# One counted threshold fewer in a top-k search, and the first convolutions spread more densely behind it

**Trace summary.** One profiled execution on the slowest core, in us unless ns is written; L12 is line 12 of the kernel. 1 busy time (PEld: TensorE's weight loads), 2 busy tenths in 40 slices (PEclk: granted clock), 3 DMA queues, 4 the chain that ended last, 5 costly groups with the idle time before them and its releaser, 6 DMA issues.

```text
span 847.0 us, 12010 instructions
## 1 busy us (share of the span) xinstructions
PE 667.6 (79%) x3034; PEld 501.8 (59%) x3034; DVE 520.5 (61%) x1671; ACT 271.5 (32%) x599; POOL 432.0 (51%) x449
## 2 busy tenths in 40 slices
PE   2579896555199886788788747999999999999950
PEld 1345553333187764566666636888888888888730
DVE  3887884999868777777777441643543534534422
ACT  1113343889023220233434402332332332322200
POOL 1377887101022220266666650677676676676752
PEclk9998999968599997899999867999999999999965
DMA  7135655446837864355543525899999999999578
GB/s 267 59 113 171 206 190 210 145 146 255 280 124 293 293 228 170 124 184 162 205 156 120 190 86 197 219 261 242 238 248 241 240 263 225 246 255 240 75 176 240
DMA packets 94692, 169.08 MB, mean 200 GB/s; under 512 B 10944, under 2 KB 60032, under 8 KB 94656
## 3 DMA queue, kind: packets, MB, share of 16 engines
q1 hardware_dynamic: 70368, 137.05, 47.6%
q0 software_dynamic: 23424, 30.70, 19.7%
q10 hardware_dynamic: 864, 0.93, 0.3%
HBM read 94.30 MB, written 74.33 MB: 199 GB/s over the span
## 4 chain that ended last, share of the span: by engine, by line
PE 51%; DVE 20%; issue 9%; DMA 7%; POOL 4%; ACT 2%; another core or an unknown queue 2%; DVEq 1%; SPq 1%; POOLq 0%
PE psum L1005 13%; PE psum L1018 6%; PE psum L1009 6%; PE psum L787 5%; PE psum L1023 4%; PE psum L993 4%; PE psum L859 3%; POOL xs_rows L683 3%; DVE hh L1481 2%; PE psum L945 2%; PE psum L934 2%; DVE qT L1432 2%; DMA Z<-in_woutT 2%; DVE stats L1292 1%
## 5 line engine op out<-in xcount | busy, mean ns | idle before, releaser
L720 POOL DMA_INDIRECT acc<-hh,toki x128 | 198.7, 1552 | 101.1 <-DVE hh L1793 59.9
L1793 DVE TENSOR_SCALAR hh<-psum,wtok 128x256 f32<-128x256 f32 x128 | 56.0, 480 | 155.8 <-DMA acc<-hh,toki 93.7
L683 POOL DMA_INDIRECT xs_rows<-Z,slot x96 | 96.5, 1005 | 60.8 <-DVE slot L1673 34.7
L1005 PE MATMUL psum<-qT,Z 128*128 128x256 f32 x512 | 122.5, 383 | 3.4 <-DVE hh L1783 3.4
L1005 PEld LDWEIGHTS psum<-qT,Z 128*128 128x128 f32 x512 | 93.0, 192 | 14.1 <-issue 3.9
L613 POOL TENSOR_TENSOR rstd<-mv,neghalf 128x1 f32<-128x1 f32 (+1 forms) x48 | 30.4, 634 | 114.8 <-DVE mv L1295 114.8
L1229 ACT ACTIVATE qT<-psum 128x512 f32<-128x512 f32 x64 | 38.3, 598 | 101.5 <-PE psum L993 99.7
L787 PE MATMUL psum<-wt,hTs 128*128 128x512 f32 x128 | 63.8, 644 | 8.3 <-ACT hTs L1100 8.3
L1009 PE MATMUL psum<-qT,Z 128*112 128x256 f32 x256 | 66.6, 383 | 0.0
L934 PE MATMUL psum<-qT,wt 128*128 128x256 f32 (+1 forms) x192 | 54.3, 441 | 14.9 <-DVE H L1678 14.9
L1018 PE MATMUL psum<-Z,hh 128*128 128x256 f32 x256 | 61.0, 381 | 1.2 <-DVE hh L1783 1.2
(11 more groups left out here) (303 smaller groups left out, 1279.9 us busy)
## 6 DMA issues: line engine op xcount, KB each, us to landing
Z<-in_wexp SPq DMA_DIRECT2D x66, 496.0 KB
xs_rows<-fill SPq DMA_DIRECT2D x64, 272.0 KB, 3.4
Z<-xs_rows SPq DMA_DIRECT2D x64, 272.0 KB
kv_rows<-Z SPq DMA_DIRECT2D x12, 688.0 KB, 3.7
kvb<-kv_rows SPq DMA_DIRECT2D x8, 688.0 KB
Z<-co_rows SPq DMA_DIRECT2D x8, 688.0 KB
Z<-kv_rows SPq DMA_DIRECT2D x8, 688.0 KB
acc<-fill SPq DMA_DIRECT2D x4, 1024.0 KB, 8.5
```

What stands on the lines that cost most here:

```text
L683: pool.indirect_dma_start(out=xs_rows[:, :], out_offset=bass.IndirectOffsetOnAxis(ap=slot[:, t, k:k + 1], axis=0), in_=H[:, t, :], in_offs ...
L720: pool.indirect_dma_start(out=acc[s % 2][:, :], out_offset=bass.IndirectOffsetOnAxis(ap=toki[:, g, j:j + 1], axis=0), in_=y_sb[:, s, j, :] ...
L1005: m = pe.matmul(pA[par][:, g * CAP:(g + 1) * CAP], wgu_sb[:, s, k, g * P:(g + 1) * P], xT[:, par, k, :], start=(k == 0), stop=(k == 1))
L1793: m = dve.tensor_scalar(y_sb[:, s, j, :], pY[par][:, j * D:(j + 1) * D], wtok[:, g, j:j + 1], None, ALU.mult)
```

**Timings so far.**

| what | value |
|---|---|
| median of 3 runs | 850.15 us (846.21 to 851.72) |
| the profiled execution's own time | 848.79 us |
| its span in the trace | 847.0 us |
| mean granted TensorE clock | 0.91 |
| PE busy | 667.6 us (79%) |
| DVE (VectorE) busy | 520.5 us (61%) |
| ACT (ScalarE) busy | 271.5 us (32%) |
| POOL (GpSimd) busy | 432.0 us (51%) |

**Task.**

```python
z = x_flat @ ternary_quant(W_syn).T + b_syn          # 2048 rows x 1024
k = max(1, int(N * (1.0 - TARGET_SPARSITY)))         # 102
topv, _ = jax.lax.top_k(z, k)
thresh = topv[:, -1:]
hidden = jnp.where(z >= thresh, jax.nn.relu(z), 0.0)
out = hidden @ ternary_quant(W_out).T + b_out
```

**Patch.** The number of counted thresholds falls from four to three, so the masked and verified one is the fourth. Two instead of three early convolutions are then copied out within the rounds, and the other six, instead of five, between the sixteen verifications, after every second one instead of every third. Nothing else is edited; whatever is sized by `ROUNDS` follows.

```diff
-    ROUNDS = 4
+    ROUNDS = 3
     AIM, NEAR = TOPK - 4, TOPK - 8
@@
             for t in range(NT):
                 verify(t)
-                if t % 3 == 1:
-                    keep_conv(ROUNDS - 1 + t // 3)
+                if t % 2 and t // 2 < NPAIR - ROUNDS + 1:
+                    keep_conv(ROUNDS - 1 + t // 2)
```

**Estimate beforehand.** VectorE was taken to bound the kernel from the first threshold to the second half of the feed-forward layer. One round off, 850.15 - 12.3 = 837.9, forecast 838.0 us, range 833 to 845; DMA might give back 0 to 3 us.

**After the run.** Run time went down by 1.6%.

| what | before | changed |
|---|---|---|
| median of 8 runs | 849.53 us (846.21 to 851.72) | 835.92 us (834.77 to 837.13) |
| ratio, 95% interval | | 0.9841 (0.9822 to 0.986) |
| the profiled execution's own time | 848.79 us | 833.7 us |
| span in the trace | 847.0 us | 831.9 us |
| mean granted TensorE clock | 0.91 | 0.92 |

The gain is 13.6 us by the medians, and 11.9 to 15.1 us by the interval times 849.53. The two profiled executions are 15.1 us apart.

What follows compares the result with a forecast made beforehand.

Steps and rivals of the forecast that it cites:

- one round of 12.3 us: Threshold search: two rounds' counts start 12.27 us apart on VectorE, all on the path, so removing one is worth 12.3 us.
- What bounds this stage: First threshold to second half of the feed-forward layer: VectorE bounds the kernel, busy 19.65 of 20 us in the middle.
- What moved: Between the verifications: six convolution copies instead of five; ScalarE has 10 us to spare, DMA is the closer limit.
- give-back: Loads and stores squeezed into less time during the masks: expected to end before them and return 0 to 3 us.
- the sixth copy: ScalarE, between the verifications: one more convolution copy takes 1.4 to 2.8 us of its 10 us to spare.
- The strongest way to the other side: Threshold search: some row stays outside 94 to 102, the loop over 16 tiles runs, kernel near 1,340 us; chance 0.2.
- The price of the loop: Loop over all 16 tiles: some 26 passes per tile at no less than 1.18 us, 490 us or more.

**Why the prediction was right.**

The forecast took one round of 12.3 us off the 850.15 us of the kernel before (the median of three runs; that of eight is 849.53 us) and came to 838.0 us in a range of 833 to 845. The changed kernel took 835.92 us. The main cause of the gain is that one round of the threshold search went, a serial stretch of 12.35 us on VectorE that nothing else hid: from the first count to the first mask the search took 40.15 us before and 27.80 us after. With only the round removed and the copies spaced as before, the kernel took 836.48 us against 848.53 us. With only the copies spaced more densely it took 848.97 us against 848.53 us, ratio 1.0 (0.9982 to 1.0019).

- **What bounds this stage.** The prediction read from the chain of waits that VectorE's counts, small operations and masks follow each other without a gap, and took 12.3 us for a round from the distance of two rounds' counts. This held on both sides: a fifth counted threshold lengthened the search by 12.15 us, the third one's removal shortened it by another 12.33 us. One reading in it was loose: it put ScalarE's eight counts of a round on the path too. They run beside VectorE's eight and were read 0.6 us before them (170.59 against 171.16 us, in the kernel before). So the start-to-start distance of two rounds is the measure, and no sum of busy times.

- **What moved.** One more early convolution had to be copied out while ScalarE verifies, and the prediction allowed 0 to 3 us of give-back, with memory as the closer limit. Memory did hold the convolutions up more: behind the first one, TensorE's matmuls waited for the loads of their products three times (4.3 us) instead of once (1.9 us), and ScalarE waited 4.7 us for convolutions, which it never did before. The prediction let the sixth copy take 1.4 to 2.8 us of ScalarE's spare time; with the waiting 6.2 us went, and the margin before VectorE asks for the counts fell from 10.3 to 4.1 us. It cost nothing, since all of it lay in slack: the stretch from the first mask to the second half stayed at 42.4 us (42.5 before). No give-back shows in this stretch.

- **What the denser copies were worth.** Nothing that shows. With the round removed and the old spacing, the verifications even ended with the old margin of 10.3 us, and the lengths of the search and of the masks were the same within 0.1 us. Some spacing has to be given, since a sixth copy must find a place; which one it is makes no difference on the chain. In the time a small one isn't excluded: the ratios to the kernel before, each from its own executions, are 0.987 with the old spacing and 0.9841 with the denser one, and their intervals only just overlap.

- **The strongest way to the other side.** The prediction named a row that three counts and the point after them leave outside the window of 94 to 102, with a chance of 0.2, from an estimate by which some ten rows are still outside after three points and a few tenths after four. In the changed kernel the loop doesn't run: none of its operations is in the trace. This is where the forecast depended on a chance, 0.8 by its own estimate and not by any row; that no row was missed in these runs is in that part luck. With one threshold fewer the loop does run: at least one row is outside after three points, and the kernel took 1408 us. That agrees with the estimate, but how many rows there are, and how near any row came after four points, was not measured. The price of the loop was put too low: 490 us at least by 26 passes of 1.18 us per tile, measured 584.9 us. The operations of the loop took 516 us, and what was missing beside them is some 69 us between the passes: each round of eights takes 2.8 us from start to start, of which the passes themselves are 1.23 and 1.30 us (the second with its load of the values). The sum for this case, near 1,340 us, also added the loop to the kernel before, with the round still in; without the round it would have been near 1,328 us.

- **What stays open.** The medians differ by 13.6 us, 1.3 more than a round. The interval (11.9 to 15.1 us) holds 12.3, so the times need no further cause. The stages behind the search, which the change doesn't touch, took 615.4 us in the changed kernel's profile, 618.4 before, and 617.5, 621.3 and 624.5 in the runs with three, four and five counted thresholds. They differ by 2.1 us between the two kernels with three counted thresholds, and by 2.9 us between the two with four, so 3 us between two single profiles need no difference in the search. With two counted thresholds, where the second half starts latest by far, they took 618.9 us. Whether the length of the search has a part in these stages is not shown; the runs on both sides (12.05 us for the round alone, 14.0 us more for a fifth count) leave 1 to 2 us open.

**What to carry to other kernels.**

Where a search alternates full passes with small decisions, price one round by the distance between two rounds' starts on the chain, and take it off whole if the engine has no gap there. A round may be dropped only as long as the last point still catches every row: dropping the next one saved 12.3 us of search too and brought in a loop of 585 us, because the fallback is one branch for all tiles. Work that is squeezed behind a shorter stage first eats the margin of the engines beside the chain; read that margin before calling it free (here it fell from 10.3 to 4.1 us, and to 0.6 us when one more round was dropped).

**What the runs showed of the hardware.**

A counting pass of VectorE takes almost twice a plain one: over the same 1024 fp32 elements per partition the count (a compare that also sums into an accumulator) took 1275 ns, the plain copy 694 ns, and the masking pass, a `scalar_tensor_tensor` with two tensor operands, 1268 ns (all three in the run with two counted thresholds). The Trainium skill, "VectorE: DVE Perf Modes", in its section on the perf-mode tier table, gives fp32 copies and `tensor_scalar` twice the rate of fp32 `tensor_tensor`, and "SBUF — State Buffer", under who interferes with whom, excepts the `tensor_scalar` that also writes out its accumulator from the two-port modes. The trace agrees with both: the copy takes little more than half of the masking pass, and the count with its accumulator as long as the masking pass.

While the fallback loop ran, TensorE did two matmuls (0.41 us) and nothing else, and its granted clock stood at 0.5 of full speed (1.2 GHz), as the stretch of the loop in the run with two counted thresholds has it (PE, PEld, DVE, ACT, POOL busy, clock, DMA share, GB/s):

```profile
200.00:787.00 587.00, 0.41 (x2) 0.32 (x2) 516.68 (x626) 0.00 (x0) 0.00 (x0) 0.50 0.02 8
```

It showed 0.93 over all that came behind the loop, as in the changed kernel, so this cost nothing visible: the second half and all behind it took 618.9 us, beside 615.4 to 624.5 us in the other runs.
